# Block solve of gated delta-rule memories: decay moved ahead of update, next value taken early, and the solved rows of three head pairs turned by TensorE and ScalarE

## The diff under test

In each block, a row's decay is now applied before its update, and the update takes its coefficient from a new table (`KI0`) that GpSimd makes: key products times `fade`, the exponential of the decay's logarithm, made once by ScalarE. The value step of the next row stands right behind the update of the nearest row. The weighing and the sum of a block are done inside the next block. The solved rows of pairs 0, 1 and 2 are turned by 248 small TensorE matmuls with the identity into four PSUM banks, which ScalarE copies out; pair 3 keeps the transposes. ScalarE makes the upper scores and decays of the next pair ahead of the residual and the gates, `coefs` runs a block earlier for the first two boundaries, and one half gate of the third solve moves from block 3 to block 2.

```diff
@@ -81,7 +81,7 @@
     for c in range(1, NC):
         if c == 2:
             yield ("scores", 3), 12
-        yield from ((("core", c - 1, 0), 8), (("core", c - 1, 1), 8))
+        yield from ((("turn", c - 1), 4), (("core", c - 1, 0), 8), (("core", c - 1, 1), 8))
         if c == 1:
             yield ("scores", 3, 0), 12
         yield from ((("values", c), 8), (("project", c - 1), 8), (("gates", c), 8))
...
@@ -559,9 +561,24 @@
                     mm(psum[:, bank(), :], wproj[3][:, c * 128:(c + 1) * 128],
                        hnT[:, 4 * i:4 * i + 4].rearrange("p b j t -> p (b j t)"), start=True, stop=True).then_inc(bank_filled, 1)
 
+            def turn(c):
+
+                for hh in range(2):
+                    pe.wait_ge(head_step[hh], steps_to(c + 1))
+                pe.wait_ge(x3_done, c + 1)
+                for hh in range(2):
+                    for k in range(2):
+                        o = bank()
+                        for t in range(16 * k, min(16 * k + 16, T)):
+                            for j in range(4):
+                                p = slice(32 * j, 32 * j + 32)
+                                last = mm(psum[p, o, 32 * (t % 16):32 * (t % 16) + 32], xx(1024 * hh + t, (32, TP))[p], late_("eye")[p, 32 * j:32 * j + 32],
+                                          start=True, stop=True, tile_position=(32 * j, 32 * j), skip_group_check=True)
+                        last.then_inc(bank_filled, 1)
+
             def core(c, r):
 
-                pe.wait_ge(ct_done, 2 * c + 2)
+                pe.wait_ge(bank_free, ends["turn", c])
                 pe.wait_ge(bank_free, ends["values", c])
                 o = [bank() for j in range(4)]
                 for i in range(16):
@@ -579,10 +596,10 @@
             def last_core():
 
                 c = NC - 1
-                pe.wait_ge(ct_done, 2 * c + 2)
+                pe.wait_ge(ct_done, 2)
                 pe.wait_ge(bank_free, ends["gates", c])
...
-                    act.wait_ge(routed, 1)
                 for i in range(8):
                     o = filled()
                     f(GT[:, :, 4 * i:4 * i + 4, :].rearrange("p j b t -> p b j t"),
                       psum[:, o, :].rearrange("p (b j t) -> p b j t", b=4, j=4), ACT.Silu).then_inc(bank_free, 1)
+
+            def turn(c):
+
+                act.wait_ge(core_sq, 8 * c)
+                for hh in range(2):
+                    for k in range(2):
+                        o, a, z = filled(), 16 * k, min(16 * k + 16, T)
+                        f(CT[:, hh, :, a:z].rearrange("p b t -> p t b"), psum[:, o, 0:32 * (z - a)].rearrange("p (t b) -> p t b", b=TP),
+                          ACT.Copy).then_inc(bank_free, 1)
 
             def core(c, r):
...
@@ -859,6 +884,8 @@
             first_values()
             scores(0)
             log_and_exp()
+            act.wait_ge(routed, 1)
+            f(fade[:], gg[:], ACT.Exp).then_inc(fade_made, 1)
             decays3(0)
             norms(0)
             decays(0, 1)
...
@@ -881,6 +908,7 @@
                 if c == 2:
                     scores(3, 1)
                     log_and_exp()
+                turn(c - 1)
                 core(c - 1, 0)
                 decays(c, 0)
                 core(c - 1, 1)
@@ -889,13 +917,15 @@
                 if c == 1:
                     scores(3, 0)
                 values(c)
+                if c + 1 < NC:
+                    log_and_exp()
+                    scored(c + 1, 1)
+                    decays3(c + 1)
+                    decays(c + 1, 1)
                 residual(c - 1)
                 gates(c)
                 log_and_exp()
                 if c + 1 < NC:
-                    scored(c + 1, 1)
-                    decays3(c + 1)
-                    decays(c + 1, 1)
                     scored(c + 1, 0)
             last_squares(0)
             act.wait_ge(gated, 2 * NC - 2)
...
@@ -978,6 +1009,12 @@
                     m = r - 1 + (15 if r > 1 else 15)
                     tt(ar(KK0[c % 2] + 32 * r, (992, 2), (32, n), (1, m)), ar(KQS0 + 64 * r + 1, (2048, 2), (64, n), (1, m)),
                        grid(minus, 2 * T, r, (T, 2), (1, n), (0, m)), ALU.mult).then_inc(kk_made, 1)
+                pool.wait_ge(kk_made, 3 * c + 2)
+                pool.wait_ge(fade_made, 1)
+                for r, n, d in ((1, 3, 3), (4, 25, 4)):
+                    last = tt(ar(KI0[c % 2] + 4 * r, (4 * T, 2), (4, n), (1, d)), ar(KK0[c % 2] + 33 * r - 1, (992, 2), (33, n), (-1, d)),
+                              grid(fade, H * TP, 2 * c * TP + r, (TP, 2), (1, n), (0, d)), ALU.mult)
+                last.then_inc(kk_made, 1)
 
             def rows(c):
 
...
@@ -1377,27 +1431,52 @@
                         at = 3 * S + 192 * hh if a else (3 - hh) * S
                         return ps(at + (s - a) * w, *([] if m is None else [(w, m)]), (1, w))
 
+                    def value(hh, r):
+                        done(hh, stt(col(hh, r), now(hh, r), bk[:, c % 2, hh, r:r + 1], ar(M0 + MASK_AT[b] + (r - a) * w, (1, w)),
+                                     ALU.mult, ALU.mult))
+
+                    def decay(hh, r):
+                        x = now(hh, a, r - a)
+                        done(hh, tt(x, x, ar(ST0 + STEP_AT[-1] * hh + STEP_AT[b] + (r - a - 1) * w, (0, r - a), (1, w)), ALU.mult))
+
+                    entered = list(steps_of)
                     for hh in range(2):
                         after(hh)
                         if hh and not a:
-                            dve.wait_ge(head_step[0], steps_to(c, 6))
+                            dve.wait_ge(head_step[0], entered[0])
                         done(hh, nc.vector.tensor_copy(now(hh, a, n), col(hh, a, n)))
-                    for r in range(a + n - 1, a - 1, -1):
-                        mask = ar(M0 + MASK_AT[b] + (r - a) * w, (1, w))
-                        for hh in range(2):
-                            after(hh)
-                            done(hh, stt(col(hh, r), now(hh, r), bk[:, c % 2, hh, r:r + 1], mask, ALU.mult, ALU.mult))
+                    for hh in range(2):
+                        after(hh)
+                        value(hh, top)
+                    for hh in range(2):
+                        decay(hh, top)
+                    ready, nearest = list(steps_of), [0, 0]
+                    for r in range(top, a, -1):
                         for s in range(r - 1, a - 1, -1):
                             for hh in range(2):
                                 if s == r - 1:
-                                    after(hh)
-                                k0 = KK0[c % 2] + 992 * hh + 32 * r + s
+                                    dve.wait_ge(head_step[hh], ready[hh])
+                                k0 = KI0[c % 2] + 4 * T * hh + 4 * r + r - 1 - s
                                 done(hh, stt(now(hh, s), col(hh, r), arena[:, k0:k0 + 1], now(hh, s), ALU.mult, ALU.add))
-                        if r > a:
+                                if s == r - 1:
+                                    nearest[hh] = steps_of[hh]
+                        for hh in range(2):
+                            dve.wait_ge(head_step[hh], nearest[hh])
+                            value(hh, r - 1)
+                        if r - 1 > a:
                             for hh in range(2):
-                                after(hh)
-                                x = now(hh, a, r - a)
-                                done(hh, tt(x, x, ar(ST0 + STEP_AT[-1] * hh + STEP_AT[b] + (r - a - 1) * w, (0, r - a), (1, w)), ALU.mult))
+                                dve.wait_ge(head_step[hh], steps_of[hh] - 1)
+                                decay(hh, r - 1)
+                        ready = list(steps_of)
+                        if b and r == top:
+                            for hh in range(2):
+                                dve.wait_ge(head_step[hh], entered[hh])
+                                weighed_block(hh, b - 1)
+                            weighed_at = list(steps_of)
+                        if b and r == top - 1:
+                            for hh in range(2):
+                                dve.wait_ge(head_step[hh], weighed_at[hh])
+                                sum_block(hh, b - 1)
                     if a:
                         past = [ps(2 * S + 192 * hh, (w, n), (1, w)) for hh in range(2)]
                         for hh in range(2):
...
@@ -1406,25 +1485,11 @@
                         for hh in range(2):
                             done(hh, nc.vector.tensor_copy(ps(3 * S + 384 + 48 * hh, (1, w)),
                                                            ar(PA0 + PAST_AT[-1] * hh + PAST_AT[b] + (n - 1) * w, (1, w))))
-                    else:
-                        for hh in range(2):
-                            after(hh)
-                    for hh in range(2):
-                        done(hh, tt(ps(S * hh, (w, n), (1, w)), col(hh, a, n),
```

(82 more changed lines are left out.)

## What the kernel has to compute

```python
q = _l2norm(_silu(h @ Wq)...); k = _l2norm(_silu(h @ Wk)...); v = _silu(h @ Wv)
beta = sigmoid(h @ Wb); g = -exp(A_log) * softplus(h @ Wa + dt_bias)   # zero where a memory is not chosen
def step(S, x):
    qt, kt, vt, bt, gt = x
    S = S * jnp.exp(gt)[..., None, None]
    kv = jnp.einsum('bhk,ebhkv->ebhv', kt, S)
    delta = (vt[None] - kv) * bt[..., None]
    S = S + kt[None, :, :, :, None] * delta[..., None, :]
    ot = jnp.einsum('bhk,ebhkv->ebhv', qt * scale, S)
    return (S, ot)
core = jnp.einsum('ble,eblhv->blhv', w_full, o)
core = core * rsqrt(mean(core * core, axis=-1) + 1e-5) * o_norm_weight * _silu(h @ Wg)
return core.reshape(Bs, Ls, VDIM) @ Wo
```

## The kernel as it stood

| what | value |
|---|---|
| median of 3 runs | 619.22 us (618.2 to 621.13) |
| the profiled execution | 621.74 us, span 620.2 us |
| VectorE (DVE) busy | 516.3 us, 83% |
| TensorE (PE) busy | 419.6 us, 68% |
| ScalarE (ACT) busy | 280.7 us, 45% |
| GpSimd (POOL) busy | 322.1 us, 52% |
| granted TensorE clock | 0.791 of full speed, mean |

### Its profile

The page is one execution under the profiler, slowest core; times in us unless marked ns, Lnnn a source line. Parts: engine busy times, 40 slices in busy tenths (PEclk is TensorE's granted clock), DMA queues, the critical chain, the costliest instruction groups (busy, mean ns, idle before and its releaser), DMA issues. The chain is left out here.

```text
span 620.2 us, 14829 instructions
## 1 busy us (share of the span) xinstructions
PE 419.6 (68%) x5688; PEld 301.3 (49%) x5688; DVE 516.3 (83%) x1900; ACT 280.7 (45%) x506; POOL 322.1 (52%) x703
## 2 busy tenths in 40 slices
PE   4898395498939899325079997622897415792668
PEld 3666375375617566123038855421784113681527
DVE  4976758636689999999999989899996999999243
ACT  5215531777576655515066266340627233333170
POOL 1653000400468887398878149886662988830000
PEclk9978759588869877857589997565899567897589
DMA  9500000000002471081001000810000000000003
GB/s 189 146 1 1 2 0 1 0 1 2 4 0 71 121 155 45 27 113 27 1 1 71 2 0 16 175 20 0 2 2 1 1 2 2 2 1 0 4 0 132
DMA packets 35414, 20.72 MB, mean 33 GB/s; under 512 B 25616, under 2 KB 31120, under 8 KB 35216
## 3 DMA queue, kind: packets, MB, share of 16 engines
q1 hardware_dynamic: 35344, 19.78, 13.7%
HBM read 11.45 MB, written 8.32 MB: 32 GB/s over the span
## 5 line engine op out<-in xcount | busy, mean ns | idle before, releaser
L1431 DVE TENSOR_TENSOR psum<-psum,arena 128x200 f32<-128x200 f32 (+5 forms) x192 | 87.2, 502 | 0.0
L1435 DVE TENSOR_TENSOR arena<-arena,psum 128x200 f32<-128x200 f32 (+5 forms) x192 | 85.9, 493 | 0.0
L518 PE MATMUL psum<-hnT,keep 128*128 128x512 f32 x128 | 70.6, 702 | 20.6 <-ACT kqs L750 18.2
L577 PE MATMUL psum<-sq,keep 128*128 128x512 f32 x48 | 33.9, 872 | 67.1 <-DVE gbuf L1451 67.1
L1395 DVE SCALAR_TENSOR_TENSOR psum<-arena,psum 128x58 f32<-128x58 f32 (+6 forms) x368 | 67.8, 262 | 0.0
L615 PEld LDWEIGHTS psum<-keep,gbuf 128*128 128x128 f32 x248 | 58.2, 310 | 14.9 <-DVE gbuf L1480 6.0
L1009 POOL TENSOR_TENSOR arena<-arena 128x240 f32<-128x240 f32 (+14 forms) x120 | 54.5, 455 | 9.4
L615 PE MATMUL psum<-keep,gbuf 128*128 128x128 f32 x248 | 55.9, 375 | 5.1 <-DVE gbuf L1480 5.1
L1008 POOL TENSOR_TENSOR arena<-arena 128x240 f32<-128x240 f32 (+14 forms) x120 | 54.1, 451 | 9.4
L1006 POOL TENSOR_TENSOR arena<-arena 128x240 f32<-128x240 f32 (+14 forms) x120 | 51.3, 428 | 9.4
L518 PEld LDWEIGHTS psum<-hnT,keep 128*128 128x128 f32 x128 | 27.5, 225 | 57.1 <-ACT kqs L750 26.6
(11 more groups left out here) (226 smaller groups left out, 1028.7 us busy)
## 6 DMA issues: line engine op xcount, KB each, us to landing
scratch<-s SPq DMA_DIRECT2D x24, 256.0 KB, 2.7
arena<-scratch SPq DMA_DIRECT2D x24, 256.0 KB, 5.3
arena<-in_xT_dram SPq DMA_DIRECT2D x3, 672.0 KB
out_dram<-h SPq DMA_DIRECT2D x7, 256.0 KB, 2.0
keep<-in_late_dram SPq DMA_DIRECT2D x1, 1453.5 KB, 6.9
arena<-in_early_dram SPq DMA_DIRECT2D x1, 896.0 KB, 5.2
arena<-in_xT_dram SPq DMA_DIRECT2D x1, 588.0 KB
out_dram<-h SPq DMA_DIRECT2D x1, 192.0 KB, 1.9
```

Of the source, the lines that this page charges most:

```text
L518: mm(psum[:, o, :], wproj[1 - w][:, c * 128:(c + 1) * 128], hnT[:, b:b + 4].rearrange("p b j t -> p (b j t)"), start=True, stop=True).then ...
L577: mm(psum[:, x, :], late_("headsum"), sq[:, j, :], start=True, stop=True).then_inc(bank_filled, 1)
L1431: done(hh, tt(ps(S * hh, (w, a), (1, w)), ps(2 * S + 192 * hh + k * w, (0, a), (1, w)), key(hh, a + k, (1, a), (0, w)), ALU.mult))
L1435: done(hh, tt(col(hh, 0, a), col(hh, 0, a), ps(S * hh, (w, a), (1, w)), ALU.add))
```

## Measured

Run time went up by 4.0%.

The changed kernel takes 644.16 us (median of 4 runs, 642.71 to 646.37) against 619.18 us for the kernel before, measured beside it: ratio 1.0402, 95% interval 1.0363 to 1.0442. It is 25 us slower, where 615 us and at most 621 had been forecast. The profiled execution has a span of 644.8 us.

The account below looks back on a forecast made before the run. VectorE, busy 83% of the span, was taken as the bound where the change acts. Terms -0.5 + 4 - 6 - 2.8 + 1 = -4.3 from 619.22 gave 615 us, range 605 to 621.

Parts of the forecast that it names:

- the size of the turn: Between solve and core on TensorE: 248 small matmuls and four copies come first, core over about 13 us after the old solve.
- The 3 us stall forecast at a half gate: VectorE at the first boundary: half gate starts near 13.8 us after the old solve ends, with a 3 us stall.
- The boundaries: Between solves: first gains 0.5 us, second loses about 4 us, third gains about 6 us.
- The pace: TensorE's turn priced at core's rate: 256 core matmuls from 270.84 to 278.40, including a 3.5 us hole.
- strongest way to a slower kernel: TensorE's holes double in the turn, every half gate waits 5 us more, ending at 623 us; chance of slower 0.12.
- a loss of 4 us at the gate: Second boundary: turning first adds about 6 us to the squares' chain, earlier ScalarE work takes 2 us off.
- The block order: Inside solves, narrow decays no longer wait for updates: 1.2 us per solve, 4.8 in all, 2 hidden by stalls.
- The two waits of 8.4 us: VectorE waiting for ScalarE at two pair starts: should nearly go with upper scores and decays ahead of the residual.
- the transposes were worth 11 us: Two transposes leaving VectorE take 3.67 us per pair, 11 us over three pairs.
- The first solve starts 1.4 us later (forecast 1): Start of the kernel: the new key table costs the first solve about 1 us.

## Afterwards

### Why the prediction was wrong

**The main cause.** Turning the solved rows on TensorE puts 496 matmul instructions per pair (as the trace records them) between the end of a solve and the core matmuls whose squares VectorE's half gates wait for. That turn lasts 14.9, 18.4 and 13.9 us up to the start of core at the three boundaries, and VectorE waits 21.3 us in one place and 23.4 us in two others (11.95 and 11.44), where it had waited 3.0 us in one; the transposes that it saved were worth 11 us. With the turn given back to VectorE and all the rest of the change kept, the kernel took 612.03 us against 618.64 before; with the turn alone added to the kernel before, it took 658.16 us; with half of the turn's tokens left out and the copies kept, 624.86 us in place of 644.16. The cause is shown from both sides. TensorE's clock is no rival: it was granted at 0.50 (1.2 GHz) in core at the first boundary before, and at 0.50 to 0.57 in the three turns after, and the part on the hardware below shows that 128 records and the hole behind them took 4.00 us at either level.

**The step that failed: the size of the turn.** The prediction took the turn for 248 small matmuls and gave it the pace of the core matmuls, whose 256 records took 7.6 us with one hole (an idle stretch in which nothing is waited for); so turn and core together were to be over 13 us after the solve. But 248 is the count of calls in the source, and 256 is a count of records in the trace. Each float32 call of these two stages leaves two: core's source has 128 calls for those 256 records, and the turn's 744 calls for three pairs show as 1488. Turn and core are 752 records, not 504, and core ended 20.8 us after the first solve (268.85 to 289.67). The 3 us stall forecast at a half gate measured 11.95 and 11.44 us. The boundaries were to give -0.5, +4 and -6 us; they gave +7.2, +14.7 and +2.4, which is 27 of the 29 us between forecast and result.

**The pace was not the error.** The prediction's pace, 7.56 us for 256 records, is 29.5 ns for each. By it the 504 records of its own count take 14.9 us, so its 13 us was 2 us short even so; the 752 records that ran take 22.2 us, and 20.8 were measured. The holes are in this pace. At the first boundary the first 193 records of the turn took 2.96 us without a hole; behind them every 128 records took 2.05 us and a hole of 1.3 to 2.5 us, about half the pace. The prediction named holes that double in the turn as its strongest way to a slower kernel, which comes nearest to what happened, but 5 us more at three half gates give 630 us from its 615, not the 623 that it wrote.

**The wait that was not seen.** VectorE may not write a block's sum over the rows that TensorE has yet to turn. At the second boundary the turn stands behind a scores stage, and VectorE waited 21.31 us for it at the first block sum. The prediction had no such wait, only a loss of 4 us at the gate. It mattered little where the wait stood: with the turn moved ahead of the scores it went to 0.6 us, VectorE waited 16.7 us at the half gate in its place, and the time was 640.39 us. That the second boundary would lose the most was right.

**The block order.** It was to bring 1.2 us per solve, since narrow decays no longer wait for updates. Without VectorE's waits for other engines, the four solves took 371.2 us before, 368.9 us after, and 370.9 us with the new order but the turn given back to VectorE; the first solve, which has no such wait, took 0.3 us more after. So it brought 0.3 to 2.3 us in all, not 4.8, and why the two kernels with the new order differ by 2.0 us stays open. The decays of 8 columns did not wait before: two of 8 columns started 0.21 us ahead of the next instruction before (375.73 to 375.94) and 0.20 us ahead after, and a whole step of the last rows (value, decay, update) took 0.75 us before (375.19 to 375.94) and 0.74 us after (377.41 to 378.15). That two records together span 0.30 us had been read as a wait, but records of VectorE overlap at their ends; the spacing of starts is what a step costs. The timeline of VectorE after:

```profile
377.68 0.24 DVE L1440 TENSOR_TENSOR psum<-psum,arena 128x8 f32<-128x8 f32 x2
377.88 0.36 DVE L1460 SCALAR_TENSOR_TENSOR psum<-arena,psum 128x8 f32<-128x8 f32 x2
```

The summed busy time of the decays did fall, from 35.5 to 32.3 us, and those of the other block steps a little, which is mostly less overlap of records and not less time.

**What held.** The two waits of 8.4 us at the pair starts went, as forecast, and the transposes were worth 11 us. The first solve starts 1.4 us later (forecast 1); 0.8 us of it is a longer wait for GpSimd just before it (2.50 us in place of 1.66), which makes the new key table, and the rest arose ahead of that. These show in the 612.03 us of the kernel without the TensorE turn.

### What to carry to other kernels

Count instructions as the trace records them, not as the source calls them, before pricing a stage by another's pace: here each float32 matmul call of the turn and of core is two records. Work taken off the busiest engine is worth its busy time only if the engine that takes it does not then stand ahead of it in a chain; 3.7 us per pair of transposes on VectorE became 14 to 18 us on TensorE, in front of squares that VectorE needs. What a dependency costs is read from the spacing of starts with and without it, not from summed durations.

### What the runs showed of the hardware

Long runs of these small matmuls are bound by something other than the array. Inside a burst of the turn 128 matmul records, each with its weight load, take 2.05 us, 16 ns each; then TensorE stands for 1.3 to 2.8 us with the release marked "issue". Wherever such a run has a hole at both ends it is exactly 128 records long, in the turn and in core, before and after the change and in all four experiments; behind other work up to 272 records went without a hole.

A faster clock did not help. The same stretch of core at the second boundary, in the kernel before and then in the changed kernel with the turn given back to VectorE:

```profile
391.44 2.04 PE L571 MATMUL psum<-arena,vbuf 32*64 32x32 f32 x128 [0.25 <-issue]
395.44 1.55 PE L571 MATMUL psum<-arena,vbuf 32*64 32x32 f32 x89 [1.97 <-issue]
```

```profile
388.18 1.47 PE L588 MATMUL psum<-arena,vbuf 32*64 32x32 f32 x128 [0.93 <-issue]
392.18 1.55 PE L588 MATMUL psum<-arena,vbuf 32*64 32x32 f32 x89 [2.53 <-issue]
```

The 128 records took 2.04 us at a granted clock of 0.50 (1.2 GHz) and 1.47 us at 1.00 (2.4 GHz), but the hole behind them grew from 1.97 to 2.53 us: 4.00 us from start to start both times. With the DMA nearly idle (4 GB/s) it was 3.73 us both times: a burst of 2.05 us at 0.50 in the turn of the changed kernel (495.89 to 499.62), and one of 1.47 us at 1.00 in core of the kernel with half the turn (500.97 to 504.70). The period does go with the load on the DMA: in the turns of the changed kernel a burst and its hole took 3.73 us each at the third boundary, where the DMA moved 4 and 7 GB/s, and 4.55 and 4.82 us where it moved 216 and 215 GB/s; at 116 to 195 GB/s it was 4.00 and 4.01 us. The instruction queue of the profile's part 3 grows with the matmuls, here the kernel before's line and then, in a fence of its own, that of the kernel after:

```profile
q8 instruction: 45, 0.74, 0.5%
```

```profile
q8 instruction: 56, 0.92, 0.6%
```

The 1488 added matmuls and as many weight loads are 2976 instructions for 11 packets, 271 each, and a packet is 16.4 KB. That the holes are waits for instructions fits this, the bursts and the slower periods beside other transfers, but no run fed the instructions in another way, so it is a reading, not shown.

The Trainium skill, "Runtime: NRT & Kernel Launch", section "Instruction fetch mechanics", says that instructions come in blocks of 16 KiB, 256 of them; the packets of 16.4 KB and the bursts of 128 matmuls with 128 weight loads agree. It also says that crossing a block is mostly hidden; here it was not, if the holes are that: 1.3 to 2.8 us after each block in the turn.
